# An AdaLN block on one core: the roundings of queries and keys in slots 0 and 1, the query reads ahead of the value reads, the result store one slot later, and the drain and the final inputs in another order

## The chip, the core and the metric

One Trainium2 chip, one of its cores. The metric is the device time of one execution in microseconds (us); a kernel's time is the median of its runs. The core has five engines that run side by side: TensorE (PE in the rows; its weight loads are PEld), VectorE (DVE), ScalarE (ACT), GpSimd (POOL), and SyncE (SP), which here only issues transfers. Each engine runs its own instructions in program order and waits on semaphores for the others. Transfers are carried by 16 DMA engines, whoever issued them.

## The reference

`x` is 32 batches of 256 tokens of 128 features, float32. One block:

```
mod = silu(c) @ wmod -> sa, ca, ga, sb, cb, gb   (ga, gb: sign kept, |.| at least 0.25)
h = layernorm(x) * (1 + ca) + sa
q, k, v = h @ W.T + b, each RESHAPED (b, s, e) -> (b, 16 heads, 256, 8): no transpose
scores = where(-128 <= j - i < 128, q k^T, 0) * 8**-0.5 ; probs = softmax(scores)
x = x + ga * (probs @ v, heads back to features)
h = layernorm(x) * (1 + cb) + sb
gate = softmax(h @ w_gate.T), the 2 best of 8 experts per token, by their gate values
x = x + gb * sum over them of gate * (gelu(h @ W1 + b1) @ W2 + b2)
```

Scores outside the window are 0, not minus infinity, so they still count in the softmax.

## The kernel before

**Attention** works on chunks of two batches; there are 16 chunks. A chunk has 8 slots, a slot takes four heads of one batch, so there are 128 slots (`GROUPS`), written out one after another for every engine (`over_groups`), with 15 more slots in which the pipeline empties (the drain). In the code `G` is the slot's number, `T` its chunk, `s` the slot in the chunk (0 to 7), and `j` or `g % GB` the slot in the batch (0 to 3). What one slot does belongs to several groups of heads at once: PE makes the scores of group G (`scores`, L1399 and L1402), the shifted queries of G-1 (L1450, L1453), the shifted scores of G-2 (L1414) and the weighted values of G-3 (L1435). DVE takes the row maxima of G (`maxima`, L993, four a slot, then `nshift`, L1045). ACT takes the exponentials of G-2 (L1233). POOL zeroes what lies outside the window (L702, L704). The four scores of a slot go through two PSUM banks in turn, so `scores(2)` waits until DVE has read the maxima of `scores(0)`: when DVE stands still, PE does soon after.

Between these, each chunk prepares later ones:

- x of chunk T+3 is loaded into `x_in` (SP, `load_x_at`, L422) and read by DVE in slot 5 (`layer_stats`, L822; it waits for the load). `layer_mean` follows in slot 6, POOL takes the power -1/2 in slot 7 (`layer_power`, L629 and L631), DVE makes `mean_off` from it (`layer_offset`, L832) in slot 0 of the next chunk, behind its first maxima, and ACT normalises four tiles (`normalise`, L1198) in slots 0, 1, 2 and 4.
- queries and keys of chunk T+2 are projected in slots 4 to 6, flattened by ACT in slots 5 (keys) and 6 (queries) (`flatten`, L1186), written to DRAM (`write_flat`, L449) and read back in another layout (`read_compact`, L456, four transfers of 64 KB each for keys and for queries). In the next chunk ACT rounds them to a high part (`round_high`, L1192: keys in slot 0, queries in slot 2), DVE makes the low part (`remainder`, L848: keys at the end of slot 1, queries at the end of slot 3), SP writes both to DRAM (`write_image`, L469: keys in slot 2, queries in slot 4) and reads them into `k_diag` (`read_keys`, L477, slot 4) and `q_pack` (`read_queries`, L484, slot 5), four transfers of 192 KB each.
- values go the same way through DRAM; `load_v` (L443, slot 4) reads them in two transfers of 128 KB, in pieces of 8 numbers (32 bytes).

SP issues all of this in one queue, in the order of the code. What waits there holds up all that stands behind it.

**Per batch** POOL finishes x after attention (L764 to L773, `x_new`, semaphore `s_fin`), SP stores it to `x_mid` (L568, at `g % GB == 1`), the layer norm and the routing of the second half follow, and POOL scatters the rows of a batch to their experts' regions with four indirect DMAs (L724: two at `g % GB == 1`, two at `g % GB == 2`).

**The experts** then take 72 steps of 256 rows. SP loads the rows (`tile_load`, L589, four ahead), PE turns and multiplies them, ACT takes the GELU and scales, POOL scatters the result to `y_token` (L786). Behind the first four loads SP issues sixteen loads of the final x (`fin_x`, L596, 256 KB each). **At the end** the two parts of every token are added and written out.

## Time and profile before

| what | us |
|---|---|
| median of 3 runs (lowest, highest) | 1182.74 (1179.04, 1188.64) |
| the profiled execution, its own time | 1185.57 |
| its span | 1183.6 |
| set-up | 0 to 45 |
| attention, 128 slots | 45 to 790: 745.0, PE busy 670.7, granted PE clock 0.95 |
| drain | 790 to 842: 52.0, PE busy 16.7, POOL 36.4 |
| 72 expert steps | 842 to 1137: 295.0, PE busy 282.7, DMA share 0.29 |
| final sums and output | 1137 to 1183.6: 46.6, DMA share 0.75 |

Over the whole span PE is busy 86%, DVE 61%, ACT 58%, POOL 60%. The profile is of one execution on the one core; times are us from the span's start. A row of the timeline has the start, the duration, the engine, the line, the operation and its tiles, and in brackets the time for which the engine stood idle before it and what ended that. A clock of 1.00 is 2.4 GHz, 0.50 is 1.2 GHz.

### The profile page before, as it was taken

The page shows a single profiled execution, that of the slowest core. Times are in us where ns is not written, and L with a number is a line of the kernel's source. Part 1 is how long each engine was busy: PE and PEld are TensorE (multiplying, and loading weights), DVE is VectorE, ACT ScalarE, POOL GpSimd, SP SyncE. Part 2 cuts the span into 40 slices and gives each one's busy share as a digit, 9 for nine tenths or more (in the row PEclk, how much of TensorE's full clock was granted, in tenths as well). Part 3 has the DMA queues.
Part 4 walks back from the last instruction along what each step waited for, and adds up shares of the span by engine and source line. Part 5 has one row for each costly group of instructions (what it writes and reads, how often), then busy time and mean ns, then how long its engine had stood idle before and what let it go on. Part 6 is the DMA issues. An engine that isn't in the chain of part 4 may idle for free.

```text
span 1183.6 us, 26492 instructions
## 1 busy us (share of the span) xinstructions
PE 1016.0 (86%) x7939; PEld 789.9 (67%) x7939; DVE 719.8 (61%) x2383; ACT 688.6 (58%) x1715; POOL 716.0 (60%) x991
## 2 busy tenths in 40 slices
PE   4388798898989988989889899992489999999967
PEld 2366576676666766767667677771379988888942
DVE  3356576776676767757767677762645555555525
ACT  3167575676766766767767677772235555555510
POOL 9125376686766866767768677777335555555530
PEclk9589898999988989989999999996689999999989
DMA  3779765747567466475674675511532222222238
GB/s 88 163 166 243 159 126 138 142 129 146 122 152 145 121 120 148 135 152 110 158 149 126 121 151 151 90 37 36 183 99 66 68 71 65 69 69 65 62 127 322
DMA packets 334587, 147.72 MB, mean 125 GB/s; under 512 B 212650, under 2 KB 298228, under 8 KB 334484
## 3 DMA queue, kind: packets, MB, share of 16 engines
q1 hardware_dynamic: 323284, 124.24, 46.7%
q0 software_dynamic: 8704, 17.97, 4.5%
q10 hardware_dynamic: 2496, 4.23, 0.9%
q8 instruction: 53, 0.87, 0.3%
q14 instruction: 50, 0.41, 0.1%
HBM read 81.06 MB, written 65.26 MB: 124 GB/s over the span
## 4 chain that ended last, share of the span: by engine, by line
POOL 39%; issue 30%; DMA 12%; PE 8%; DVE 4%; SPq 3%; ACT 1%; DVEq 1%; POOLq 1%; ACTq 0%
POOL x_expert L724 10%; DMA y_token<-y_out,dest 7%; POOL probs L704 7%; POOL probs L702 5%; POOL o_tmp L734 2%; POOL rstd L638 2%; POOL h2f L769 2%; POOL h_rows L750 2%; POOL x_res L773 2%; POOL h2f L746 2%; PE pO L1567 2%; DMA fin_y<-y_token 2%; POOL h2f L764 2%; POOL y_token L786 1%; ACT y_out L1313 1%
## 5 line engine op out<-in xcount | busy, mean ns | idle before, releaser
L786 POOL DMA_INDIRECT y_token<-y_out,dest x144 | 155.1, 1077 | 146.3 <-issue 78.5
L993 DVE TENSOR_REDUCE row_max<-pS1a 128x2 f32<-128x512 f32 x256 | 174.7, 682 | 69.3 <-PE pS1a L1402 68.7
L702 POOL TENSOR_SCALAR_AFFINE_SELECT probs<-probs 128x512 f32<-128x512 f32 x128 | 92.7, 724 | 203.4 <-ACT probs L1233 202.2
L993 DVE TENSOR_REDUCE row_max<-pS1b 128x2 f32<-128x512 f32 x256 | 174.1, 680 | 47.7 <-PE pS1b L1402 46.8
L1399 PE MATMUL pS1a<-k_diag,q_pack 128*128 128x256 f32 x512 | 135.7, 348 | 62.5 <-DVE row_max L993 45.0
L1233 ACT ACTIVATE probs<-pS2a 128x512 f32<-128x512 f32 x256 | 153.4, 599 | 54.9 <-PE pS2a L1414 50.4
L1233 ACT ACTIVATE probs<-pS2b 128x512 f32<-128x512 f32 x256 | 155.0, 606 | 30.5 <-PE pS2b L1414 30.2
L1399 PEld LDWEIGHTS pS1a<-k_diag,q_pack 128*128 128x128 f32 x512 | 82.4, 200 | 115.6 <-DVE row_max L993 59.4
L724 POOL DMA_INDIRECT x_expert<-h_rows,row_i x128 | 131.7, 1029 | 35.5 <-issue 35.5
L1567 PEld LDWEIGHTS pO<-w_ring,hidT 128*128 128x128 f32 x1152 | 138.8, 195 | 19.0 <-issue 17.7
L1567 PE MATMUL pO<-w_ring,hidT 128*128 128x128 f32 x1152 | 146.5, 281 | 4.9 <-DVE y_sum L1149 4.9
L1435 PE MATMUL pO<-probs,v_slot 128*32 128x256 f32 x2048 | 145.8, 405 | 0.1
L1414 PE MATMUL pS2b<-q_shift,k_diag 128*128 128x256 f32 x512 | 127.4, 331 | 4.0 <-ACT probs L1233 1.2
L1399 PE MATMUL pS1b<-k_diag,q_pack 128*128 128x256 f32 x512 | 115.6, 308 | 16.5 <-DVE row_max L993 16.0
L1414 PE MATMUL pS2a<-q_shift,k_diag 128*128 128x256 f32 x512 | 122.5, 321 | 2.7 <-ACT probs L1233 2.7
L1313 ACT ACTIVATE y_out<-y_sum,row_gate 128x128 f32<-128x128 f32 x144 | 50.0, 394 | 126.8 <-DVE y_sum L1149 126.8
L1399 PEld LDWEIGHTS pS1b<-k_diag,q_pack 128*128 128x128 f32 x512 | 81.2, 196 | 39.0 <-DVE row_max L993 26.6
L1435 PEld LDWEIGHTS pO<-probs,v_slot 128*32 128x32 f32 x2048 | 55.4, 113 | 52.7 <-issue 20.5
L704 POOL TENSOR_SCALAR_AFFINE_SELECT probs<-probs 128x512 f32<-128x512 f32 x128 | 90.4, 706 | 0.0
L1238 ACT ACTIVATE q_shift<-pB 128x256 fp32r<-128x256 f32 x128 | 49.3, 385 | 69.5 <-PE pB L1453 69.2
L1414 PEld LDWEIGHTS pS2b<-q_shift,k_diag 128*128 128x128 f32 x512 | 81.8, 200 | 7.4 <-ACT probs L1233 6.0
L1116 DVE COPY w_ring<-experts 128x1156 f32 x72 | 55.5, 771 | 49.0 <-PE pO L1567 35.3
(219 smaller groups left out, 2169.4 us busy)
## 6 DMA issues: line engine op xcount, KB each, us to landing
images<-high SPq DMA_DIRECT2D x64, 256.0 KB, 2.3
k_diag<-images SPq DMA_DIRECT2D x64, 192.0 KB
q_pack<-images SPq DMA_DIRECT2D x64, 192.0 KB
xs<-x_expert SPq DMA_DIRECT2D x72, 130.0 KB, 2.4
flats<-flat SPq DMA_DIRECT2D x32, 256.0 KB, 6.2
compact<-flats SPq DMA_DIRECT2D x128, 64.0 KB, 2.8
images<-low SPq DMA_DIRECT2D x32, 256.0 KB, 2.1
fin_y<-y_token SPq DMA_DIRECT2D x16, 512.0 KB, 5.5
```

The lines of the kernel that those rows point to most:

```text
L702: pool.affine_select(out=pr[:, :, P:2 * P], in_=pr[:, :, P:2 * P], compare_op=ALU.is_ge, fill=0.0, base=0, pattern=[[0, HG], [-1, P]], cha ...
L704: pool.affine_select(out=pr[:, :, 2 * P:3 * P], in_=pr[:, :, 2 * P:3 * P], compare_op=ALU.is_ge, fill=0.0, base=-1, pattern=[[0, HG], [1, P]],
L724: pool.indirect_dma_start(x_expert[:, :], bass.IndirectOffsetOnAxis(ap=row_i[:, b, k, e:e + 1], axis=0), h2_rows[:, b, e, k, :], None).the ...
L786: pool.indirect_dma_start(y_token[:, :], bass.IndirectOffsetOnAxis(ap=dest[:, (u - 1) % SU, k:k + 1], axis=0), y_out[:, (u - 1) % 2, k, :] ...
L993: dve.tensor_reduce(row_max[:, g % 2, h, :], pS1[h % 2][:, :].rearrange("p (k j) -> p k j", k=NBLK), AX_X, ALU.max).then_inc(s_red, 1)
L1116: dve.tensor_copy(w_ring[:, r, :], experts[:, bass.ds(e, 1), :].rearrange("p o n -> p (o n)")).then_inc(s_w, 1)
L1233: act.activation(probs[:, g % 2, h, :], pS2[h % 2][:, :], ACT.Exp).then_inc(s_exp, 1)
L1313: act.activation(y_out[:, q, k, :], y_sum[:, q, k, :], ACT.Copy, scale=row_gate[:, (u - 1) % SU, k:k + 1]).then_inc(s_yout, 1)
L1399: pe.matmul(pS1[h % 2][:, k * S:(k + 1) * S], q_pack[:, par, s, k * P:(k + 1) * P], k_diag[:, par, h, s, :], start=(k == 0), stop=False, s ...
L1414: last = pe.matmul(pS2[h % 2][:, k * S:(k + 1) * S], k_diag[:, g2 // CG, h, g2 % CG, k * P:(k + 1) * P], q_shift[:, g % 2, :], start=True, ...
L1435: last = pe.matmul(pO[SLOT * h:SLOT * h + SLOT, 0:S], v_slot[:, g3 // CG, k, g3 % CG, h, :], probs[:, (g - 3) % 2, h, k * S:(k + 1) * S], ...
L1567: last = pe.matmul(pO[:, k * E:(k + 1) * E], hidT[:, q, c, k * P:(k + 1) * P], w, start=(c == 0), stop=(c == HC - 1))
```

## The change

Seven edits, all of order:

1. The queries are rounded by ACT in slot 1 instead of 2, their low part is made by DVE in slot 2 instead of 3, and SP writes the queries' image and reads `k_diag` in slot 3 instead of 4.
2. `read_queries` follows `read_keys` at once, in slot 3, ahead of `load_v` and of the load of x; before, it stood behind both.
3. DVE's `layer_offset` goes from behind the first maxima of slot 0 to the end of slot 0. ACT normalises two tiles in slot 2 and one in slot 3 instead of one each in slots 0, 1 and 2; the last stays in slot 4.
4. The store of `x_mid` goes from `g % GB == 1` to `g % GB == 2`.
5. POOL's scatter becomes a function at the end of the slot. While groups remain the order on POOL stays; in the drain all four scatters of a batch are issued at `g % GB == 0`.
6. In the drain ACT copies the masses (`o_mask`) ahead of the second layer norm instead of behind it.
7. The sixteen loads of `fin_x` are issued two by two behind the loads of expert tiles 4 to 11, instead of all at once behind the first four.

```diff
-                if soon and s == 4:
+                if soon and s == 3:
                     write_image(T + 1, 1)
                     read_keys(T + 1, 1 - par)
+                    read_queries(T + 1, 1 - par)
+                if soon and s == 4:
                     load_v(T + 1, 1 - par)
-                if soon and s == 5:
-                    read_queries(T + 1, 1 - par)
+                if farther and s == 4:
+                    load_x_at(T + 3, 1 - par)
                 if ahead and s == 5:
                     store_v(T + 2)
-                if farther and s == 4:
-                    load_x_at(T + 3, 1 - par)
...
-            for t in range(CHUNKS):
-                sp.dma_start(fin_x[:, t, :, :], x_mid_wide[t]).then_inc(s_fx, 16)
             sp.wait_ge(s_pv, GROUPS)
             for half in range(2):
                 for u in range(SU):
                     tile_load(1 + half, u)
+                    for t in range(2 * (SU * half + u), 2 * (SU * half + u) + 2):
+                        sp.dma_start(fin_x[:, t, :, :], x_mid_wide[t]).then_inc(s_fx, 16)
...
+                if G < GROUPS and g % GB in (1, 2) and live(GB * it + g // GB - 4, NB):
+                    scatter_rows(GB * it + g // GB - 4, g % GB - 1)
+                if G >= GROUPS and g % GB == 0 and live(GB * it + g // GB - 4, NB):
+                    for k in range(NBLK):
+                        scatter_rows(GB * it + g // GB - 4, k)
...
-                if ahead and not first and s == 0:
-                    layer_offset(T + 2)
...
-                if first and s == 1:
-                    layer_offset(2)
-                if soon and s in (1, 3):
-                    remainder(T + 1, s // 2)
+                if ahead and s == (1 if first else 0):
+                    layer_offset(T + 2)
+                if soon and s in (1, 2):
+                    remainder(T + 1, s - 1)
...
-                if soon and s in (0, 2):
-                    round_high(T + 1, s // 2)
+                if soon and s in (0, 1):
+                    round_high(T + 1, s)
...
-                if first and s == 2:
-                    normalise(2, 0, [0, 1])
-                if ahead and not first and s in (0, 1):
-                    normalise(T + 2, par, [s])
                 if ahead and s == 2:
+                    normalise(T + 2, par, [0, 1])
+                if ahead and s == 3:
                     normalise(T + 2, par, [2])
```

SP in slots 3 to 5 of a chunk, from the write of the queries' image to the store of the values (`v_rows`). Before:

```order
L469 DMA images<-high 128x512 [waits s_q,s_hiq]
L469 DMA images<-high 128x512
L469 DMA images<-low 128x512 [waits s_loq]
L477 DMA k_diag<-images 24x4x512 [waits s_s2,s_diag1,s_imgk]
L477 DMA k_diag<-images 24x4x512 x3
L443 DMA v_slot<-v_rows 128x32x8 [waits s_vst,s_mk,s_pv]
L443 DMA v_slot<-v_rows 128x32x8
L422 DMA x_in<-in_L_attn_x_dram 128x4x128 [waits s_xn]
L484 DMA q_pack<-images 24x4x512 [waits s_qs,s_imgq]
L484 DMA q_pack<-images 24x4x512 x3
```

and now:

```order
L469 DMA images<-high 128x512 [waits s_q,s_hiq]
L469 DMA images<-high 128x512
L469 DMA images<-low 128x512 [waits s_loq]
L477 DMA k_diag<-images 24x4x512 [waits s_s2,s_diag1,s_imgk]
L477 DMA k_diag<-images 24x4x512 x3
L484 DMA q_pack<-images 24x4x512 [waits s_qs,s_imgq]
L484 DMA q_pack<-images 24x4x512 x3
L443 DMA v_slot<-v_rows 128x32x8 [waits s_vst,s_mk,s_pv]
L443 DMA v_slot<-v_rows 128x32x8
L422 DMA x_in<-in_L_attn_x_dram 128x4x128 [waits s_xn]
```

The four query reads went from behind the load of x to ahead of the value reads; `s_loq`, for which the low image waits, now comes a slot earlier.

DVE in slot 0 of a chunk (`row_max` are the four maxima). Before:

```order
L993 TENSOR_REDUCE row_max<-pS1a 128x2 [waits s_s1]
L918 CAST row_i<-row_f 128x4 [waits s_rowf]
L931 TENSOR_TENSOR h_rows<-top_exp,gate_inv 128x2x2 [waits s_ginv]
L832 SCALAR_TENSOR_TENSOR mean_off<-mean_var,rstd 128x4 [waits s_rstd]
L993 TENSOR_REDUCE row_max<-pS1b 128x2 [waits s_s1]
```

and the end of that slot now:

```order
L1039 RECIPROCAL rden<-o_rows 128x32 [waits s_f2]
L997 TENSOR_REDUCE row_max<-pS1b 128x2 [waits s_s1]
L1047 SCALAR_TENSOR_TENSOR nshift<-row_max,nfloor 128x4x2 [waits s_earg,s_qs,s_red]
L836 SCALAR_TENSOR_TENSOR mean_off<-mean_var,rstd 128x4 [waits s_rstd]
L997 TENSOR_REDUCE row_max<-pS1a 128x2 [waits s_s1]
```

`mean_off`, which waits for POOL's power (`s_rstd`), stands behind the last maxima of the slot instead of ahead of its second.

POOL in the first slots of the drain, from the finished x of batch 30 to the masses. Before:

```order
L773 TENSOR_TENSOR x_res<-h2f,x_res 128x256 [waits s_st0,s_f4]
L702 AFFINE_SELECT probs<-probs 128x4x128 [waits s_exp]
L704 AFFINE_SELECT probs<-probs 128x4x128
L724 DMA x_expert<-h_rows,row_i 65536x130 [waits s_dup,s_gate,s_row]
L724 DMA x_expert<-h_rows,row_i 65536x130
L636 TENSOR_SCALAR var_eps<-mean_var 128x2 [waits s_n2,s_aggr2]
L638 TENSOR_TENSOR rstd<-var_eps,minus_half 128x2 [waits s_rstd2]
L724 DMA x_expert<-h_rows,row_i 65536x130 x2
L734 TENSOR_TENSOR o_tmp<-o_mask,e_shift 128x144 [waits s_e,s_mkcp]
```

and now:

```order
L771 TENSOR_TENSOR x_res<-h2f,x_res 128x256 [waits s_st0,s_f4]
L697 DMA x_expert<-h_rows,row_i 65536x130 [waits s_dup,s_gate,s_row]
L697 DMA x_expert<-h_rows,row_i 65536x130 x3
L711 AFFINE_SELECT probs<-probs 128x4x128 [waits s_exp]
L713 AFFINE_SELECT probs<-probs 128x4x128
L635 TENSOR_SCALAR var_eps<-mean_var 128x2 [waits s_n2,s_aggr2]
L637 TENSOR_TENSOR rstd<-var_eps,minus_half 128x2 [waits s_rstd2]
L732 TENSOR_TENSOR o_tmp<-o_mask,e_shift 128x144 [waits s_e,s_mkcp]
```

All four scatters now stand ahead of the last two window selects and of the power.

## Rows read from the trace of the kernel before

**Rows 1.** Waits, all engines: waiting, line, waited for; us in total, times, longest.

```profile
DVE stats L822 <- DMA x_in<-in_L_attn_x_dram: 53.1, 13, 7.8
...
DVE mean_off L832 <- POOL rstd L631: 19.2, 15, 2.3
```

**Rows 2.** Timeline of PE: start of L1450 in slots 6 and 7, chunks 8 and 13.

```profile
466.87 0.36 PE L1450 MATMUL pB<-q_pack,ident_r 128*128 128x256 f32 x1
...
476.51 0.56 PE L1450 MATMUL pB<-q_pack,ident_r 128*128 128x256 f32 x1
...
703.08 0.36 PE L1450 MATMUL pB<-q_pack,ident_r 128*128 128x256 f32 x1
...
708.26 0.38 PE L1450 MATMUL pB<-q_pack,ident_r 128*128 128x256 f32 x1
```

**Rows 3.** Windows: length, busy time of five engines, PE clock, DMA share, GB/s.

```profile
279.00:282.00 3.00, 1.70 (x14) 1.27 (x16) 2.97 (x17) 0.88 (x2) 0.25 (x1) 1.00 1.04 220
...
474.00:477.00 3.00, 3.00 (x23) 1.64 (x22) 1.74 (x11) 1.18 (x4) 2.14 (x4) 0.50 0.94 279
```

**Rows 4.** Timeline of SP, slots 4 and 5 of chunk 8 (start, us of issue).

```profile
455.54 0.32 SPq L469 DMA_DIRECT2D images<-low  x1
...
458.13 6.42 SPq L443 DMA_DIRECT2D v_slot<-v_rows  x2
464.59 2.90 SPq L422 DMA_DIRECT2D x_in<-in_L_attn_x_dram  x1
467.59 1.67 SPq L484 DMA_DIRECT2D q_pack<-images  x4
```

**Rows 5.** Timeline of DVE, chunk 4, then slots 2, 3 and 5 of chunk 8.

```profile
278.57 0.87 DVE L822 BATCH_NORM_STATS2 stats<-x_in 128x6 f32<-128x128 f32 x4 [3.07 <-DMA x_in<-in_L_attn_x_dram]
...
449.61 0.17 DVE L1045 SCALAR_TENSOR_TENSOR nshift<-row_max,nfloor 128x8 fp32r<-128x8 f32 x1
...
454.45 1.06 DVE L848 TENSOR_TENSOR low<-compact,high 128x512 fp32r<-128x512 f32 x1
...
470.48 0.87 DVE L822 BATCH_NORM_STATS2 stats<-x_in 128x6 f32<-128x128 f32 x4 [3.89 <-DMA x_in<-in_L_attn_x_dram]
```

**Rows 6.** Windows of 1 us, slot 3 of chunk 8 (columns as in Rows 3).

```profile
452.00:453.00 1.00, 1.00 (x8) 0.83 (x7) 1.00 (x6) 1.00 (x3) 0.86 (x1) 1.00 0.00 0
```

**Rows 7.** Timeline of PE: start of L1450 in slots 0 and 1, chunks 9 and 14.

```profile
481.69 0.36 PE L1450 MATMUL pB<-q_pack,ident_r 128*128 128x256 f32 x1
...
487.45 0.39 PE L1450 MATMUL pB<-q_pack,ident_r 128*128 128x256 f32 x1
...
713.18 0.36 PE L1450 MATMUL pB<-q_pack,ident_r 128*128 128x256 f32 x1
...
717.48 0.38 PE L1450 MATMUL pB<-q_pack,ident_r 128*128 128x256 f32 x1
```

**Rows 8.** Timeline of ACT, slot 0 of chunk 14.

```profile
717.69 1.11 ACT L1192 CAST high<-compact 128x512 fp32r<-128x512 f32 x1 [1.62 <-DMA compact<-flats]
```

**Rows 9.** Timeline of POOL in the drain.

```profile
809.57 1.07 POOL L724 DMA_INDIRECT x_expert<-h_rows,row_i  x1 [0.20 <-issue]
...
811.93 0.82 POOL L734 TENSOR_TENSOR o_tmp<-o_mask,e_shift 128x144 f32<-128x144 f32 x2
```

**Rows 10.** Timeline of SP at the first expert steps.

```profile
844.72 8.75 SPq L596 DMA_DIRECT2D fin_x<-x_mid  x16
```

**Rows 11.** Timeline of PE at the fifth expert tile and behind it.

```profile
861.08 0.69 PE L1535 MATMUL pB<-ident,xs 128*128 128x128 f32 x2 [3.79 <-DMA xs<-x_expert]
...
863.27 3.36 PE L1567 MATMUL pO<-w_ring,hidT 128*128 128x128 f32 x16
...
868.42 1.95 PE L1567 MATMUL pO<-w_ring,hidT 128*128 128x128 f32 x16
```

**Rows 12.** Chain of waits in order of time: a late and an ordinary landing.

```profile
877.79 6.29 DMA y_token<-y_out,dest
...
920.38 2.53 DMA y_token<-y_out,dest
```

More of the change, by code:

```diff
@@ L553, in slot @@
                     B = GB * it + g // GB - 2
+                    apart(sp, s_fin, B + 1)
+                    sp.dma_start(rows_of(x_mid_tok, B).rearrange("b p k e -> p (b k) e"),
+                                 x_new[:, B_par(g), :, :]).then_inc(s_st[B_par(g)], 16)
                     apart(sp, s_h2, B)
@@ L689, in _, with scatter_rows @@
             clear_keys(1)
+            def scatter_rows(B, k):
+                b = B % 2
+                if k == 0:
+                    apart(pool, s_row, B + 1)
+                    apart(pool, s_gate, B + 1)
+                    apart(pool, s_dup, B + 1)
+                for e in range(TOPK):
+                    pool.indirect_dma_start(x_expert[:, :], bass.IndirectOffsetOnAxis(ap=row_i[:, b, k, e:e + 1], axis=0),
+                                            h2_rows[:, b, e, k, :], None).then_inc(s_sc, 16)
             def slot(it, g):
@@ L714, in slot @@
                     batch_power(GB * it + g // GB - 2)
-                if g % GB in (1, 2) and live(GB * it + g // GB - 4, NB):
-                    B, b = GB * it + g // GB - 4, (g // GB) % 2
-                    if g % GB == 1:
-                        apart(pool, s_row, B + 1)
-                        apart(pool, s_gate, B + 1)
-                        apart(pool, s_dup, B + 1)
-                    k = g % GB - 1
-                    for e in range(TOPK):
-                        pool.indirect_dma_start(x_expert[:, :], bass.IndirectOffsetOnAxis(ap=row_i[:, b, k, e:e + 1], axis=0),
-                                                h2_rows[:, b, e, k, :], None).then_inc(s_sc, 16)
                 if g % GB == 3 and live(GB * it + g // GB - 1, NB):
@@ L1233, in exponentials, with copy_masses @@
                     act.activation(probs[:, g % 2, h, :], pS2[h % 2][:, :], ACT.Exp).then_inc(s_exp, 1)
+                def copy_masses():
+                    act.wait_ge(s_mk, batch + 1)
+                    after(act, s_f1, NBLK * (batch - 1))
+                    act.copy(o_mask[:, b4, :, :, :].rearrange("p k h v -> p (k h v)"),
+                             pB[:, 0:NBLK * H * NV]).then_inc(s_mkcp, 1)
                 if live(G - 1, GROUPS):
@@ L1253, in slot @@
                     exponentials(1)
+                if live(G - 4, GROUPS) and j == 3 and G >= GROUPS:
+                    copy_masses()
                 if j == 3 and live(B - 2, NB):
@@ L1270, in slot @@
                     modulate(T + 2)
[L1271 to L1272 removed]
+                if soon and s in (0, 1):
+                    round_high(T + 1, s)
                 if ahead and s in (5, 6):
                     flatten(T + 2, s - 5)
[L1275 to L1279 removed]
+                if live(G - 4, GROUPS) and j == 3 and G < GROUPS:
+                    copy_masses()
                 if live(G - 2, GROUPS):
                     exponentials(3)
[L1282 to L1285 removed]
                 if ahead and s == 2:
+                    normalise(T + 2, par, [0, 1])
+                if ahead and s == 3:
                     normalise(T + 2, par, [2])
```

9 lines of the change are left out of this document (removed).

## The prediction, written before the changed kernel was run

> **What bounds the kernel now.** I read the waits first, then the timelines around the longest of them. DVE waits 53.1 us in thirteen waits for the load of x [rows 1]: in every chunk but the last three it comes to slot 5 and the tile that it has to read has not landed. That is the costliest wait of attention, since PE is held with it: from the L1450 of slot 6 to that of slot 7 chunk 8 takes 476.51 - 466.87 = 9.64 us, and chunk 13, the first without such a load, 708.26 - 703.08 = 5.18 us, with the same PE work [rows 2]. The excess, 4.46 us, is more than DVE's wait of 3.89 us in that chunk [rows 5]. The windows tell why: behind the stall of chunk 8 PE has a granted clock of 0.50 (1.2 GHz) for three us, while behind chunk 4's wait of 3.07 us the clock stays at 1.00 (2.4 GHz) [rows 3, 5]. So a wait costs 4.46 / 3.89 = 1.15 times itself at the usual length, 53.1 x 1.15 = 61 us in all, and about itself where it is shorter than 3 us.
>
> The second wait is `mean_off` on POOL's power [rows 1], 19.2 us in fifteen; the first two belong to the set-up, thirteen to slot 0 of chunks 1 to 13. From L1450 of slot 0 to that of slot 1 chunk 9 takes 5.76 us and chunk 14, which has no such wait, 4.30 us [rows 7].
>
> **Edits 1 and 2, the load of x.** Why is it late? On SP, the value reads keep the queue busy for 6.42 us from 458.13, and only then, at 464.59, is x issued; DVE gets it at 470.48, 12.35 us after the value reads began [rows 4, 5]. The value reads stand behind the low image of the queries, whose write is issued at 455.54, right behind DVE's subtraction (454.45, 1.06 us) at the end of slot 3 [rows 4, 5]. Now that subtraction comes at the end of slot 2. The last operation of that slot on DVE is `nshift` at 449.61 [rows 5], so the subtraction would start at about 449.7, 4.75 us earlier, and the low image with it. But the four query reads now stand between, 1.67 us of issue, and a few tenths go on waiting for the image to land: 4.75 - 1.67 - 0.13 = 2.95 us that the value reads and x gain. The value reads also wait for PE and POOL work of slot 3, which is done by then, and SP has nothing else to wait for.
>
> The waits shrink by 13 x 2.95 = 38.4 us to 14.7 us; the shortest, about 3.1 us, all but goes. What is left is short, so by chunk 4 it costs itself and no clock: 61 - 14.7 = 46 us gained. The bounds: 16 us, if the transfers and not the issue set the landing (first rival), and 61 us, if x is in time everywhere.
>
> In slot 3 the DMA engines are idle (share 0.00 in the window from 452) [rows 6], so I charge the query reads, 4 x 192 KB, only with their issue time. A rule speaks for less: the Trainium skill ("DMA: Bandwidth & Descriptors", Bandwidth, Measured) has 1 MB take 6.15 us, 341 GB/s. By an estimate at that rate the reads take 2.3 us instead of 1.67, x gains 2.3 us, and the result is some 8 us higher; no row of this trace shows these reads alone.
>
> **Edit 1 on the other engines.** ACT's rounding of the queries (1.1 us, as that of the keys [rows 8]) moves to slot 1, where one normalisation leaves. It stands between the third and the fourth exponential, as it did in slot 2. POOL and PE want the fourth exponential at the next slot only. I take 0; the bound is all of it, 1.1 x 14 = 15 us. DVE's subtraction delays the first maxima of slot 3 by under 1 us; DVE waits there for PE and POOL anyhow. 0.
>
> **Edit 3.** `mean_off` at the end of slot 0 finds the power ready, since it was ready 1.3 us after the first maxima. The wait goes, and nothing takes its place: chunk 14 shows the slot without it. (5.76 - 4.30) x 13 = 19 us, less 1 since the waits of the first chunks are in other company: 18 us. Lower bound 0, if another wait of the slot ends just as late.
>
> **Edit 4.** In slot 5 SP no longer stops at the store of x_mid before the keys' flat write. That advances the chain flat write, read back, rounding. It is late today only in a few chunks: 1.62 us in slot 0 of chunk 14 [rows 8]. I take 2 us.
>
> **Edits 5 and 6, the drain.** Two scatters take 811.93 - 809.57 = 2.36 us of POOL [rows 9]. They now stand ahead of the last window selects and of the power, so what waits for these comes that much later, in two of the batches; before, ACT's normalisation ran beside them. Against it POOL reaches the masses without them. Between -1 and +5 us; I take +2. The early copy of the masses helps nobody, POOL is the later one.
>
> **Edit 7.** The sixteen loads of fin_x keep SP for 8.75 us [rows 10], so tile 4 is late: PE stands 3.79 us and then has a slow clock, 3.36 us for work that takes 1.95 [rows 11]. Tile 4 now goes first: 3.8 + 1.4 = 5 us, up to 6. Against it 512 KB run beside the scatters of eight steps. A scatter beside another load took 6.29 us to land instead of 2.53 [rows 12], and steps follow each other through these landings. I take a gain of 3 us, between +6 and -9 (four such late landings, less what is saved).
>
> **Sum.** -46 - 18 - 2 + 2 - 3 = -67 us. The profiled execution took 1185.6 us, 2.8 above the median of the runs. 1185.6 - 67 = 1118.6, less 2.8: **1116 us**. This case's own range is 1100 to 1132.
>
> **The rivals.**
>
> *Transfers set the landing of x, not SP.* While DVE waits the DMA share is 1.04 at 220 GB/s [rows 3]. If the queue is full from the image to x, the query reads ahead of x cost 786 KB / 220 GB/s = 3.5 us, x gains 4.75 - 3.5 = 1.25 us, thirteen times 16 us, and the clock stays low in some chunks. 1185.6 - 16 - 18 - 2 + 2 - 3 = 1149, 1146 by the median. For: the value reads are 8192 pieces of 32 bytes and hold SP by themselves. Against: the idle engines of slot 3 [rows 6].
>
> *A new wait, and slower.* The queries' rounding in slot 1 waits for the queries' read back (`s_cinq`), one slot earlier than today. ACT then holds the fourth exponential, POOL and PE behind it. To undo the 67 us it has to wait 67 / 13 / 1.15 = 4.5 us in every chunk. If the read back came 6.3 us too late, the length of a late landing [rows 12], it would cost 6.3 x 1.15 x 13 = 94 us: 1116 + 94 = 1210 us. For: the chunk gets shorter, and in chunk 14, behind the short chunk 13, even the keys' rounding waited [rows 8]. Against: it waited 1.62 us a slot earlier, edit 4 frees SP just there, and the reads of the queries follow the keys' directly.
>
> *Slot 0 keeps its length*, as another wait stands behind that for the power. 1116 + 18 = 1134 us. For: DVE also waits for POOL in this slot. Against: chunk 14.
>
> *The spread loads slow the scatters* at their full price: 1116 + 12 = 1128 us.
>
> *The change does nothing*: x lands as late as before relative to DVE, as the whole chain moves with the slots. 1183 us. It needs edits 1 and 2 to cancel exactly.
>
> **Chances.** Forecast 0.60, transfers 0.15, slot 0 0.10, scatters 0.07, slower 0.04, nothing 0.04. The likeliest gives the time, 1116 us. The range goes up to the transfers' case, 1150, and down to 1098, where x is in time everywhere; that leaves the last two cases and the tails out. The measurement tells 1% (12 us) from no change. Faster by more than that: the first four cases, 0.92; within it 0.04; slower 0.04.
>
> **What will show it.** DVE's waits for x: about 15 us in all instead of 53, and the value reads begun 3 us earlier against slot 4. The slot 6 to 7 distance near 6 us and a clock of 1.00 behind it. The wait for the power gone from slot 0, the distance there near 4.3 us. No stall of PE at the fifth tile. Attention over at about 723 instead of 790, the drain 2 us longer, the expert steps 3 us shorter. Waits of ACT's rounding for `compact` in slot 1 would be what makes the prediction wrong, or a wait for x that stays over 2.5 us.

## The result, and the profile after the change

The changed kernel takes **1200.5 us** (median of 4, 1198.0 to 1202.8), the kernel before 1184.0 us beside it (1179.0 to 1188.6): ratio 1.014, 95% interval 1.009 to 1.019. It is slower by 1.4%, where 1116 us and "faster" were forecast.

The profiled execution took 1201.9 us (span 1199.9) against 1185.6. By stages, from PE's rows: the last slot of attention begins at 808.5 us instead of 793.0 (+15.5); the drain, from there to PE's first transposed tile, takes 56.5 instead of 50.2 us (+6.3); from that tile to the last expert matmul 283.0 instead of 290.0 (-7.0); the rest 51.9 instead of 50.4 (+1.4, rounded). That is the whole +16.3.

Slot by slot of attention, from the start of PE's `pB<-q_pack` of one slot (L1450 before, L1455 after) to the next, in us. The first two rows are chunk 8, the last two sum chunks 0 to 13:

| slot | 0 | 1 | 2 | 3 | 4 | 5 | 6 | 7 |
|---|---|---|---|---|---|---|---|---|
| before | 5.76 | 5.09 | 5.01 | 5.14 | 5.80 | 6.10 | 9.64 | 5.18 |
| after | 5.64 | 5.16 | 5.85 | 4.92 | 5.80 | 7.03 | 8.66 | 4.90 |
| sum before | 74.5 | 73.5 | 72.8 | 72.4 | 81.2 | 85.1 | 134.3 | 70.2 |
| sum after | 72.8 | 71.2 | 82.4 | 69.5 | 81.5 | 95.7 | 132.2 | 70.4 |

Slots 6 and 0, where 64 us were to be gained, give 4; slots 2 and 5, charged with nothing, cost 20. The waits of the changed kernel (engine, line, releaser: total us, times, longest):

```profile
DVE stats L826 <- DMA x_in<-in_L_attn_x_dram: 48.7, 13, 11.5
DVE stats L859 <- POOL x_res L771: 42.5, 31, 5.0
POOL h_rows L748 <- DMA x_expert<-h_rows,row_i: 38.3, 13, 3.5
PE pB L1455 <- DVE nshift L1047: 28.6, 39, 1.6
DVE rden L1039 <- POOL o_rows L737: 23.8, 15, 3.3
ACT high L1194 <- DMA compact<-flats: 21.8, 4, 17.9
```

The wait for x is nearly what it was [rows 1]. That for the power in slot 0 is gone, and `rden` waits for POOL in its stead (10.3 us in 16 before). New are `h_rows`, which must not be overwritten before the scatter of the batch before has landed, and PE's for `nshift` (3.1 us in 7 before).

**Why x is as late.** SP's queue around slot 4 of chunk 8, which begins on PE at 461.44 (start, duration, line, transfer, count):

```profile
457.48 0.32 SPq L469 DMA_DIRECT2D images<-low  x1
457.91 1.64 SPq L477 DMA_DIRECT2D k_diag<-images  x4
459.65 1.69 SPq L484 DMA_DIRECT2D q_pack<-images  x4
461.45 9.66 SPq L443 DMA_DIRECT2D v_slot<-v_rows  x2
471.15 2.91 SPq L422 DMA_DIRECT2D x_in<-in_L_attn_x_dram  x1
```

The value reads begin with slot 4 and not 3.2 us behind it, as forecast. But they take 9.66 us to issue instead of 6.42 [rows 4], and x is issued 9.7 us into slot 4, where it was 9.6. Over chunks 2 to 12 the value reads start 2.7 to 3.2 us into slot 4 before and -0.1 to 1.1 after, x 9.0 to 10.1 before and 9.0 to 10.3 after.

**Slot 5.** POOL and DVE in chunk 8. `h_rows` starts 3.00 us late, so the selects, `x_res` and DVE's statistics of it follow late, and PE's slot ends 0.9 us later than in chunk 8 before:

```profile
464.11 0.73 POOL L744 TENSOR_TENSOR h2f<-h2f,cs_all 128x256 f32<-128x256 f32 x1
467.84 0.73 POOL L748 TENSOR_TENSOR h_rows<-h2f,cs_all 128x256 f32<-128x256 f32 x1 [3.00 <-DMA x_expert<-h_rows,row_i]
471.70 0.73 POOL L771 TENSOR_TENSOR x_res<-h2f,x_res 128x256 f32<-128x256 f32 x1
...
472.47 0.49 DVE L859 BATCH_NORM_STATS2 stats<-x_res 128x6 f32<-128x128 f32 x2 [1.79 <-POOL x_res L771]
476.76 0.87 DVE L826 BATCH_NORM_STATS2 stats<-x_in 128x6 f32<-128x128 f32 x4 [2.55 <-DMA x_in<-in_L_attn_x_dram]
```

**Slot 2.** Its end in chunk 8, DVE and then POOL. `nshift` takes 1.08 us, where it took 0.17 [rows 5]: it starts while POOL's first select runs and ends with the second one.

```profile
455.38 1.08 DVE L1047 SCALAR_TENSOR_TENSOR nshift<-row_max,nfloor 128x8 fp32r<-128x8 f32 x1
456.38 1.07 DVE L852 TENSOR_TENSOR low<-compact,high 128x512 fp32r<-128x512 f32 x1
...
455.21 0.64 POOL L711 TENSOR_SCALAR_AFFINE_SELECT probs<-probs 128x512 f32<-128x512 f32 x1
455.79 0.64 POOL L713 TENSOR_SCALAR_AFFINE_SELECT probs<-probs 128x512 f32<-128x512 f32 x1
456.40 1.08 POOL L635 TENSOR_SCALAR var_eps<-mean_var 128x2 f32<-128x2 f32 x1
```

Before, `nshift` of that slot began at 449.61 and the select behind it:

```profile
449.72 0.63 POOL L702 TENSOR_SCALAR_AFFINE_SELECT probs<-probs 128x512 f32<-128x512 f32 x1 [0.97 <-ACT probs L1233]
```

### The profile page after: what moved, and what is told of

The parts are those of the page before. It is cut to its first block, busy times and chain, and to the rows that moved or that the text cites. A ratio compares the mean times of both kernels' runs of the same rounds, so it can differ in the third digit from the quotient of the medians.

```text
span 1199.9 us, 26479 instructions
## 1 busy us (share of the span) xinstructions
PE 1015.9 (85%) x7939; PEld 789.5 (66%) x7939; DVE 727.9 (61%) x2383; ACT 686.7 (57%) x1715; POOL 706.6 (59%) x991
## 4 chain that ended last, share of the span: by engine, by line
POOL 37%; issue 29%; DMA 21%; PE 5%; DVE 3%; SPq 3%; POOLq 1%; ACT 0%; DVEq 0%; ACTq 0%
POOL x_expert L697 9%; DMA x_expert<-h_rows,row_i 8%; DMA y_token<-y_out,dest 8%; POOL probs L711 6%; POOL probs L713 5%; POOL y_token L790 3%; POOL rstd L637 2%; POOL h_rows L748 2%; POOL h2f L767 2%; POOL x_res L771 2%; DMA fin_y<-y_token 2%; POOL h2f L762 1%; POOL var_eps L635 1%; POOL o_tmp L732 1%; SPq L443 1%
## 5 line engine op out<-in xcount | busy, mean ns | idle before, releaser
L790 POOL DMA_INDIRECT y_token<-y_out,dest x144 | 148.5, 1031 | 145.9 <-DVE row_gate L1135 76.0
L997 DVE TENSOR_REDUCE row_max<-pS1b 128x2 f32<-128x512 f32 x256 | 174.2, 680 | 46.2 <-PE pS1b L1407 43.2
L711 POOL TENSOR_SCALAR_AFFINE_SELECT probs<-probs 128x512 f32<-128x512 f32 x128 | 89.8, 702 | 182.8 <-ACT probs L1235 182.5
L1440 PE MATMUL pO<-probs,v_slot 128*32 128x256 f32 x2048 | 147.5, 409 | 10.1 <-issue 9.9
L1572 PE MATMUL pO<-w_ring,hidT 128*128 128x128 f32 x1152 | 142.7, 277 | 7.3 <-DVE y_sum L1151 7.3
L1419 PEld LDWEIGHTS pS2b<-q_shift,k_diag 128*128 128x128 f32 x512 | 81.5, 200 | 6.6 <-ACT probs L1235 6.0
L1419 PEld LDWEIGHTS pS2a<-q_shift,k_diag 128*128 128x128 f32 x512 | 81.3, 200 | 3.7 <-ACT probs L1235 3.3
```

Source lines behind the costliest of these rows:

```text
L711: pool.affine_select(out=pr[:, :, P:2 * P], in_=pr[:, :, P:2 * P], compare_op=ALU.is_ge, fill=0.0, base=0, pattern=[[0, HG], [-1, P]], cha ...
L790: pool.indirect_dma_start(y_token[:, :], bass.IndirectOffsetOnAxis(ap=dest[:, (u - 1) % SU, k:k + 1], axis=0), y_out[:, (u - 1) % 2, k, :] ...
L997: dve.tensor_reduce(row_max[:, g % 2, h, :], pS1[h % 2][:, :].rearrange("p (k j) -> p k j", k=NBLK), AX_X, ALU.max).then_inc(s_red, 1)
L1419: last = pe.matmul(pS2[h % 2][:, k * S:(k + 1) * S], k_diag[:, g2 // CG, h, g2 % CG, k * P:(k + 1) * P], q_shift[:, g % 2, :], start=True, ...
L1440: last = pe.matmul(pO[SLOT * h:SLOT * h + SLOT, 0:S], v_slot[:, g3 // CG, k, g3 % CG, h, :], probs[:, (g - 3) % 2, h, k * S:(k + 1) * S], ...
L1572: last = pe.matmul(pO[:, k * E:(k + 1) * E], hidT[:, q, c, k * P:(k + 1) * P], w, start=(c == 0), stop=(c == HC - 1))
```

## The experiments

Times are medians; each ratio is to the kernel before on the same chip, with its 95% interval. "Slot" values are those of PE as above, median of chunks 2 to 12.

**The parts of the change by themselves.**

`e12_only`, on the kernel before, with SP's order of the change in slots 3 to 5 and:

```
-                if soon and s in (1, 3):
-                    remainder(T + 1, s // 2)
+                if soon and s in (1, 2):
+                    remainder(T + 1, s - 1)
...
-                if soon and s in (0, 2):
-                    round_high(T + 1, s // 2)
+                if soon and s in (0, 1):
+                    round_high(T + 1, s)
```

> The kernel before with edits 1 and 2 alone (query rounding and subtraction a slot earlier; query image and reads ahead of the value reads). Theory A (these two edits hold the whole loss: the value reads find the query reads still in the queue and take 9 to 10 us to issue, and the scatter of rows lands so late that POOL's h_rows waits some 35 to 40 us in all): 1195 to 1202 us, the wait of DVE for x near 48 to 52 us in all, slot 5 near 7 us, slot 2 near 5.85 us. Theory B (slot 2 and slot 5 grow because edit 3 puts two normalisations into slot 2): 1180 to 1186 us, slot 2 at 5.0 us. The forecast on record would want 1184 - 46 = 1138 us.

1192.9 us, ratio 1.011 (1.005 to 1.016). Slot 2 5.85 us, slot 5 7.23, slot 6 8.79; `h_rows` waits 36.5 us, DVE for x 46.2. Time and wait for x lie 2 us below theory A's ranges, the slots where it has them: the loss of attention comes with these two edits, and the gain forecast for them is absent.

`e3_only`, on the kernel before:

```
-                if ahead and not first and s == 0:
-                    layer_offset(T + 2)
...
+                if ahead and s == (1 if first else 0):
+                    layer_offset(T + 2)
...
-                if ahead and not first and s in (0, 1):
-                    normalise(T + 2, par, [s])
                 if ahead and s == 2:
+                    normalise(T + 2, par, [0, 1])
+                if ahead and s == 3:
                     normalise(T + 2, par, [2])
```

> The kernel before with edit 3 alone (mean_off at the end of slot 0, three normalisations in slots 2 and 3). Theory A: slot 0 keeps 5.6 to 5.8 us, as DVE's reciprocal there waits for POOL's o_rows instead (near 24 us in all, 10 before); slot 2 stays at 5.0 us; 1180 to 1184 us. Theory B (two normalisations in slot 2 lengthen it by 0.8 us in 13 chunks): 1190 to 1195 us. The forecast on record would want slot 0 at 4.3 us and 1184 - 18 = 1166 us.

1183.5 us, 1.002 (0.999 to 1.006). Slot 0 5.61, slot 2 5.30 us (5.00 before), `rden` waits 27.3 us. Edit 3 alone gives 0.15 us in slot 0 and gives it back in slot 2.

`end_only`: edits 5, 6 and 7 as in the change. `e5_only`: edit 5 alone, `scatter_rows` behind the other POOL work:

```
+                if G < GROUPS and g % GB in (1, 2) and live(GB * it + g // GB - 4, NB):
+                    scatter_rows(GB * it + g // GB - 4, g % GB - 1)
+                if G >= GROUPS and g % GB == 0 and live(GB * it + g // GB - 4, NB):
+                    for k in range(NBLK):
+                        scatter_rows(GB * it + g // GB - 4, k)
```

> The kernel before with edits 5, 6 and 7 alone (scatters of the drain behind the other POOL work, masses copied earlier, the loads of fin_x spread). From the changed kernel's stages: the drain 6 us longer (from 50 to 56 us between the last attention slot and the first tile), the expert steps 7 us shorter (290 to 283): 1182 to 1185 us. If the drain's 6 us come from what attention leaves behind there and not from edits 5 and 6, the drain stays at 50 us and the time is 1176 to 1178 us. Attention's slots as in the kernel before, slot 5 at 6.1 us.

> The kernel before with edit 5 alone: the scatters of the drain (and of the slots) behind the other POOL work, four at a time. The drain took 50.2 us in the kernel before and 56.2 us with edits 5, 6 and 7. Theory A (POOL issues four scatters in a row, stands 5 us for the queue among them, and only then does the selects for which PE and ACT wait): drain 56 us, 1183 + 6 = 1188 us. Theory B (the early copy of the masses, edit 6, is what costs): drain 50 to 51 us, 1182 us.

1180.2 us, 1.001 (0.997 to 1.004), and 1189.8 us, 1.006 (1.002 to 1.009). The drain takes 56.2 and 56.3 us; 49.7 to 50.2 in every kernel without edit 5. So edit 5 costs 6.2 us, and edit 6 nothing that is seen. The expert steps take 283.1 and 285.8 us. Over all kernels here they take 285.2 to 290.2 us without edit 7 (nine profiles, mean 287.4) and 279.6 to 283.9 with it (nine, mean 282.5): it gives 4.9 us. The changed kernel's drain on POOL:

```profile
817.09 1.08 POOL L697 DMA_INDIRECT x_expert<-h_rows,row_i  x1 [0.17 <-issue]
823.16 0.96 POOL L697 DMA_INDIRECT x_expert<-h_rows,row_i  x1 [4.99 <-issue]
...
826.68 0.64 POOL L711 TENSOR_SCALAR_AFFINE_SELECT probs<-probs 128x512 f32<-128x512 f32 x1
...
833.45 0.83 POOL L732 TENSOR_TENSOR o_tmp<-o_mask,e_shift 128x144 f32<-128x144 f32 x2 [4.56 <-ACT o_mask L1240]
```

Four scatters in a row, with a stand of 4.99 us among them, hold the last selects until 826.68, 9.6 us from the first scatter's start, and then POOL waits 4.56 us for the masses, for which ACT and PE needed those selects. Before, it went from scatters to masses at 811.93 without a wait [rows 9].

**What the query reads cost.** `a_qback`, on the changed kernel:

```
                 if soon and s == 3:
                     write_image(T + 1, 1)
                     read_keys(T + 1, 1 - par)
-                    read_queries(T + 1, 1 - par)
...
+                if soon and s == 5:
+                    read_queries(T + 1, 1 - par)
```

> The changed kernel with the four query reads moved back behind the value reads and x (slot 5). Theory A (the query reads ahead fill the queue: the value reads then take 9.7 us to issue instead of 6.4, and the scatter lands too late for h_rows): value reads back at 6 to 7 us of issue, x some 4 us earlier against slot 4 (query reads 1.7 us, backlog 2 to 3 us), DVE's waits for x down from 49 to 10 us or less, slot 6 from 8.7 to 5.2 to 6 us, h_rows' waits from 38 us to under 10, slot 5 at 6.1 us: 1200 - 35 - 11 = 1150 to 1160 us. Theory B (the scatter and the values delay each other whatever stands ahead): h_rows' waits and slot 5 stay, 1165 to 1175 us.

1146.7 us, 0.969 (0.964 to 0.974): 54 us less than with the reads ahead. Chunk 8 on SP, whose slot 4 begins at 428.72, and two waits:

```profile
426.94 6.94 SPq L443 DMA_DIRECT2D v_slot<-v_rows  x2
433.92 2.89 SPq L422 DMA_DIRECT2D x_in<-in_L_attn_x_dram  x1
436.92 1.67 SPq L484 DMA_DIRECT2D q_pack<-images  x4
```

```profile
POOL h_rows L749 <- DMA x_expert<-h_rows,row_i: 26.8, 13, 2.6
DVE stats L827 <- DMA x_in<-in_L_attn_x_dram: 15.2, 7, 7.9
```

x is issued 5.2 us into slot 4 instead of 9.7. Of these 4.5 us the reads' own issue is 1.8 and the longer value reads are 2.7. Slot 6 is 5.18 us in nine of the fourteen chunks and slot 5 6.09. `h_rows` still waits 26.8 us, where under 10 was expected, so the query reads make only a part of that wait; but in chunk 8 it is 1.92 us instead of 3.00, and slot 5 no longer grows with it. Slot 2 stays at 5.85 us.

`x_early`, on the kernel before, leaves everything in place but x:

```
+                if farther and s == 3:
+                    load_x_at(T + 3, 1 - par)
...
-                if farther and s == 4:
-                    load_x_at(T + 3, 1 - par)
```

> The kernel before with one edit of mine: the load of x is issued in slot 3, ahead of the query image, the key reads and the value reads, where the queue is idle; nothing else moves. Theory A (the wait for x sets slot 6 and nothing stands behind it): the waits for x gone, slot 6 at 5.2 us instead of 9.6 in all thirteen chunks, 13 x 4.4 = 57 us less: near 1127 us, at least 1122 with the clock. Theory B (the queue is full from the image to the values whatever the order, and values or queries land later by what x takes): a new wait of PE for the values or POOL for the scatters, half of the gain or less, 1155 us or more.

1143.1 us, 0.969 (0.964 to 0.973). DVE waits for x no more, slot 6 is 5.18 us in all thirteen chunks, and its sum falls from 134.3 to 71.6 us: the 61 us that the prediction named as the ceiling are there. Of them attention keeps 41.8, so slot 6 is as theory A has it, and the time lies between the two theories. The rest comes back at a place that I had named as a rival:

```profile
ACT high L1192 <- DMA compact<-flats: 51.6, 17, 18.1
```

This was 27.4 us in 7. ACT's rounding of the keys now comes to slot 0 before the read back has landed; slot 1 sums to 83.0 us, 9.5 more. Another 4.6 us come in slot 7, where chunk 1 alone takes 11.15 us (4.89 before) beside the loads of the experts' weights.

**What lengthens slot 2.** `round_only`, on the kernel before:

```
-                if soon and s in (0, 2):
-                    round_high(T + 1, s // 2)
+                if soon and s in (0, 1):
+                    round_high(T + 1, s)
```

> The kernel before with the rounding of the queries alone moved from slot 2 to slot 1 on ACT; DVE's subtraction stays at the end of slot 3, SP's order as before. Theory A (slot 2 grew to 5.85 us since ACT without the rounding releases POOL's selects ahead of nshift, which then waits through both): nshift 1.04 us in slot 2, slot 2 at 5.6 to 5.85 us, 13 x 0.8 = 10 us more, 1190 us. Theory B (it is the subtraction at the end of slot 2 that makes room for nothing: the selects, the power behind them and DVE's mean_off of the batch): slot 2 at 5.0 us, slot 3 at 5.15 us, 1182 us.

1186.8 us, 1.003 (1.001 to 1.005). Slot 2 is 5.85 us, as in the changed kernel, by the place of one ACT instruction. DVE, then POOL, chunk 8:

```profile
447.57 1.05 DVE L1045 SCALAR_TENSOR_TENSOR nshift<-row_max,nfloor 128x8 fp32r<-128x8 f32 x1
...
447.35 0.65 POOL L702 TENSOR_SCALAR_AFFINE_SELECT probs<-probs 128x512 f32<-128x512 f32 x1
447.94 0.64 POOL L704 TENSOR_SCALAR_AFFINE_SELECT probs<-probs 128x512 f32<-128x512 f32 x1
```

Without 1.1 us of rounding before it, ACT's fourth exponential ends earlier, POOL's selects start ahead of `nshift`, and it lasts through both. The 10 us expected in all did not come: in chunks 0 to 13 slots 1 and 3 are 6.5 us shorter, slot 6 is 2.8 shorter, slot 2 is 11.3 longer.

`a_nm`, on the changed kernel, makes the selects of slot 2 wait:

```
                     apart(pool, s_exp, HG * (G - 1))
+                    if s == 2 and live(G, GROUPS):
+                        apart(pool, s_nm, G + 1)
```

> The changed kernel with one wait more: in slot 2 of each chunk POOL's window selects wait for DVE's nshift of that slot. Theory A (slot 2 grew from 5.00 to 5.85 us because ACT, rid of the query rounding, releases POOL's select before nshift starts, and nshift then lasts through both selects, 1.04 us in place of 0.17): nshift 0.17 us, slot 2 at 5.0 to 5.1 us, 13 x 0.8 = 10 us less, 1190 us. Theory B (DVE's own work in slot 2 sets its length, the overlap is a by-product): slot 2 stays at 5.8 us and the time at 1200 us.

1182.7 us, 1.002 (0.999 to 1.004), 18 us less than without this wait (15 by the two ratios), more than expected and in part elsewhere. Slot 2 is 4.94 us, but slot 3 6.01:

```profile
443.53 0.17 DVE L1049 SCALAR_TENSOR_TENSOR nshift<-row_max,nfloor 128x8 fp32r<-128x8 f32 x1
443.61 1.09 DVE L854 TENSOR_TENSOR low<-compact,high 128x512 fp32r<-128x512 f32 x1
...
443.84 1.30 POOL L713 TENSOR_SCALAR_AFFINE_SELECT probs<-probs 128x512 f32<-128x512 f32 x1 [0.51 <-DVE nshift L1049]
...
446.77 0.16 DVE L871 SCALAR_TENSOR_TENSOR mean_off<-mean_var,rstd 128x2 f32<-128x2 f32 x1 [1.19 <-POOL rstd L637]
```

The select now starts at 443.84 beside the query subtraction and takes 1.30 us, twice its time; the power behind it is late, and DVE's next `mean_off` waits 1.19 us for it. Either engine can be let ahead, the other pays within the slot. But x is issued 15.3 us behind the subtraction here and 14.8 after the change, whatever slots 3 and 5 take, so what they lose slot 6 gives back (6.0 us, from 8.7), and the 0.9 us of slot 2 remain, 10.8 us over chunks 0 to 13. Slots 3 to 6 together give some 4 us more (378.9 to 374.7), at a clock of 0.947 over the run instead of 0.936; no run isolates them.

**Why slot 0 keeps its length.** Three runs on `e3_only`. `late_power` has power and `mean_off` in slot 1:

```
-                if farther and s == 7:
-                    layer_power(T + 3)
+                if ahead and s == 1:
+                    layer_power(T + 2)
...
-                if ahead and s == (1 if first else 0):
+                if ahead and s == 1:
                     layer_offset(T + 2)
```

`e3_powend` leaves `mean_off` at the end of slot 0 and moves the call of `layer_power(T + 3)` in slot 7 behind the rest of that slot's POOL work. `e3_apart` is `e3_powend` with `mean_off` at the end of slot 1, by the last two changed lines of the diff above.

> The kernel before with edit 3 taken further: POOL's power of the layer moved from slot 7 to slot 1 and mean_off to the end of slot 1. Theory A (slot 0 kept its length since that power, 1.3 us, still stands ahead of o_tmp and o_rows on POOL, for which DVE's reciprocal waits): slot 0 at 4.3 to 4.5 us, 13 x 1.3 = 17 us less; slot 2 at 5.3 us as with edit 3 alone, 4 us more: 1168 to 1172 us. Theory B (o_rows itself, whatever stands ahead of it, sets slot 0): slot 0 stays at 5.6 us, 1183 us.

> The kernel before with edit 3, and POOL's power of the layer (1.3 us in slot 7) moved from ahead of o_tmp to the end of the slot's POOL work. In the run late_power slot 0 did fall to 4.31 us, but mean_off at the end of slot 1 waited for POOL and slot 2 took 7.7 us. Theory A (slot 0's second limit is o_rows behind that power): slot 0 at 4.3 to 4.6 us, slots 1 and 2 as with edit 3 alone (5.15 and 5.30): 13 x 1.2 = 15 us less than 1183, near 1168 us, up to 5 us given back in waits for compact. Theory B (the power, wherever it stands, holds POOL's selects of slot 0 and with them PE): slot 0 stays at 5.6 us or its 1.3 us turn up in slot 1: 1180 to 1186 us.

> The kernel before with edit 3, POOL's power of the layer at the end of slot 7's work, and DVE's mean_off at the end of slot 1, a whole slot behind the power. In e3_powend slot 0 fell to 4.31 us and slot 1 rose to 6.48, mean_off waiting for the power (24 us in all); in late_power the power stood in slot 1 and slot 2 paid. Theory A (those 1.3 us were only the wait for the power moved on, and with a slot between them nothing waits): slot 0 at 4.3, slot 1 at 5.1 to 5.2, slot 2 at 5.3 us; mean_off's wait gone; 13 x 1.3 = 17 us less, less what the rounding of the keys may wait for compact (up to 8 us): 1168 to 1175 us. Theory B (POOL itself is full over slots 7 to 1, and the selects of slot 1 are late whatever waits for the power): slot 1 stays near 6.4 us, 1183 us.

| | us | slot 0 | slot 1 | slot 2 |
|---|---|---|---|---|
| before | 1184 | 5.77 | 5.09 | 5.00 |
| e3_only | 1183.5 | 5.61 | 5.15 | 5.30 |
| late_power | 1202.1 | 4.31 | 5.14 | 7.73 |
| e3_powend | 1183.3 | 4.31 | 6.48 | 4.94 |
| e3_apart | 1191.4 | 4.31 | 6.49 | 5.01 |

Ratios of the last three: 1.016 (1.011 to 1.020), 1.000 (0.997 to 1.002), 1.008 (1.005 to 1.011). The 1.4 us move on to a later slot and never leave; the last two rows bear out theory B of `e3_powend`, that they turn up in slot 1. In `e3_apart` DVE no longer waits for the layer's power in attention, and slot 1 is as long as in `e3_powend`. In its chunk 8 POOL does the power ahead of slot 1's selects and `x_res`, and DVE waits for `x_res`:

```profile
436.11 0.21 POOL L629 TENSOR_SCALAR var_eps<-mean_var 128x4 f32<-128x4 f32 x1
436.40 1.04 POOL L631 TENSOR_TENSOR rstd<-var_eps,minus_half 128x4 f32<-128x4 f32 x1
...
440.92 0.49 DVE L856 BATCH_NORM_STATS2 stats<-x_res 128x6 f32<-128x128 f32 x2 [2.17 <-POOL x_res L771]
```

So it is not a wait for the power but POOL's work. The 8 us that `e3_apart` takes more than `e3_powend` are mostly in slot 2, which is 6.1 to 6.2 us in six of the chunks 2 to 13 and 5.0 in the others; the reason is open. `best3` takes the work out of the stretch, which only an early x allows. Its control is `x5`: `x_early` with edits 4 and 7 and `round_high` in slots 1 and 2. `best3` adds, on DVE and POOL:

```
+                if farther and s == 4:
+                    layer_stats(T + 3, 1 - par, (T + 3) // 2)
+                    layer_mean(T + 3)
...
+                if farther and s == 4:
+                    layer_power(T + 3)
```

(the latter behind `x_res`, the calls in slots 5, 6 and 7 removed.)

> The run x4 (x in slot 3, edits 4 and 7; 1131 us) with the rounding of the keys in slot 1 instead of slot 0, nothing else. Theory A (the rounding waits for compact in slot 0 only because it asks for it so early; a slot later it has landed): waits for compact down from 46 to about 20 us (those of the set-up and the last chunks), slot 1 at 5.1 to 5.2 us, 5 us less, 1126 us. Theory B (slot 1 then grows by the rounding itself, as the run best has its 6.76 us in part from there): slot 1 at 5.5 us or more, 1131 us or more.

> The run x5 with one thing more: since x is there early, its statistics and mean stand at the end of DVE's slot 4 and POOL's power behind x_res in slot 4, three slots earlier, where POOL has 1 to 2 us to spare; mean_off stays in slot 0. Theory A (the 1.46 us between slot 0 with and without the power are POOL's work itself, which POOL has no room for from slot 7 to slot 1): slots 0 and 1 together at 9.4 to 9.6 us instead of 10.85, the other slots unchanged, 12 x 1.4 = 17 us less than x5: about 1110 us. Theory B (something else than POOL's load sets slots 0 and 1): 10.8 us, no change from x5. If slot 5 or 6 grows by what slot 0 gives, POOL is full there too.

1123.5 us, 0.948 (0.943 to 0.953), and **1116.3 us, 0.942 (0.938 to 0.946)**. Slots 0 and 1 together go from 10.77 to 9.44 us. The windows of slot 0 of chunk 8, of `x5` and of `best3`, and of slot 5 of `best3` (window, length, busy time of PE, PEld, DVE, ACT, POOL, granted clock, DMA share, GB/s):

```profile
399.49:405.25 5.76, 4.54 (x44) 3.37 (x43) 4.11 (x10) 3.57 (x9) 5.44 (x10) 1.00 0.52 106
```

```profile
396.68:401.12 4.44, 4.44 (x44) 3.38 (x43) 4.07 (x10) 3.57 (x9) 4.19 (x9) 1.00 0.51 84
...
422.12:429.06 6.94, 6.36 (x50) 4.12 (x49) 5.04 (x18) 4.44 (x11) 4.48 (x8) 1.00 0.91 58
```

In `x5` POOL is busy for 5.44 of the 5.76 us, and PE for 4.54; without the power POOL has 4.19 us and PE fills the slot. Theory A holds for slots 0 and 1. But slot 5 grows from 6.09 to 6.94 us, 0.85 of the 1.33 us are given back, and the time falls by 7 us where 17 were expected. POOL is not full there: it is busy for 4.48 of the 6.94 us. DVE's statistics of x, which moved with the power, stand in that slot ahead of the maxima, and PE waits for these:

```profile
422.64 0.86 DVE L822 BATCH_NORM_STATS2 stats<-x_in 128x6 f32<-128x128 f32 x4
423.54 0.38 DVE L828 BATCH_NORM_AGGREGATE mean_var<-stats 128x2 f32<-128x6 f32 x4
...
424.55 0.51 PE L1398 MATMUL pS1a<-k_diag,q_pack 128*128 128x256 f32 x2 [0.58 <-DVE row_max L993]
```

No run moves the power without them, so for slot 5 this is read from the trace and not shown by a run.

**Towards a faster kernel.** `x4`: `x_early` with edits 4 and 7. `best`: `x4` with edit 3, the power as in `e3_powend`, the key rounding in slot 1, one `normalise` each in slots 1 and 2. `best2`: `best` with `mean_off` at the end of slot 1 and the first normalisations in slots 2 and 3.

> The kernel before with x issued in slot 3 as in the run x_early, and edits 4 and 7 with it. Theory A (x_early gave 24 us back in waits of the rounding for compact in slot 1, and the store of x_mid in slot 5, which stops the flat writes, is part of it): slot 1 from 5.5 down to 5.1 us in the chunks 3 to 13, 5 to 8 us less, and the expert steps 283 instead of 290 us: 1143 - 7 - 6 = 1130 us. Theory B (the read back is late by the transfers themselves and edit 4 does nothing): slot 1 as in x_early, 1137 us.

> A version of mine on the kernel before: x in slot 3 (x_early), edits 4 and 7, edit 3 with the power at the end of slot 7's POOL work, and the key rounding a slot LATER (slots 1 and 2 instead of 0 and 2), with one normalisation each in slots 1 and 2 and two more in 3 and 4. x4 took 1131 us with slot 0 at 5.75 and some 5 us of waits for compact. Theory A (slot 0's length is the power's place, and a later rounding of the keys takes the compact wait away): slot 0 at 4.3 us, slot 1 at 5.1 to 5.3 us: 1131 - 17 - 4 = 1110 us, up to 1118 if slot 2 stays at 5.3 us and more. Theory B (the shorter chunk makes the read back late again, and what slot 0 gives slots 1 and 2 take): 1125 to 1131 us.

> The version of 1125 us with mean_off at the end of slot 1 instead of slot 0 and the first normalisations in slots 2 and 3. There slot 1 took 6.76 us with 22 us of mean_off's waits. Theory A: slot 1 at 5.2 us, chunk 43.2 - 1.5 = 41.7 us, 12 x 1.5 = 18 us less: 1107 us; up to 1113 if slots 2 and 3 pay some tenths for the normalisations. Theory B (POOL is full there): slot 1 at 6.5 us or more, 1122 to 1128 us.

1131.1 us, 0.957 (0.952 to 0.961); 1125.1 us, 0.950 (0.946 to 0.954); 1134.5 us, 0.959 (0.956 to 0.962). Edit 4 gives attention 4.1 us (751.2 to 747.1) on top of `x_early`. `best` has slot 0 at 4.30 and slot 1 at 6.76 us, `best2` 4.31 and 6.67: the same trade again. `best2` is above even theory B's 1128 us; in every second chunk its slot 2 is 7.75 us instead of 5.0, a cost that neither theory has. `x5`, without edit 3, is faster than `best2`; from `best` it does not differ beyond the intervals. The key rounding in slot 1 makes the waits for `compact` fall from 46.5 to 3.4 us and slot 1 from 5.39 to 5.01 (`x4` to `x5`).

## Why the prediction was wrong, step by step

**Edits 1 and 2, -46 us forecast, -2 measured in slot 6, with +9.6 in slot 2 and +10.6 in slot 5.** The mechanism was seen rightly: x is late since SP is held, and x in time is worth 61 us. The step that failed is "so I charge the query reads, 4 x 192 KB, only with their issue time". The idle window [rows 6] told of the queue before the reads; the longer issue of the value reads shows that they fill it for what comes next. They cost x 4.5 us and not 1.8, and that is all that the earlier subtraction won (4.5 us against slot 4 in chunk 8, 4.75 forecast). The Trainium skill ("DMA: Bandwidth & Descriptors", Bandwidth, Measured) has 1 MB take 6.15 us in a transfer issued from GpSimd. By that time the four reads, three quarters of 1 MB, would take 4.6 us, an estimate with which the 4.5 us measured agree; the prediction's 2.3 us went by the row's 341 GB/s and are half of what the runs show.

The rival "transfers set the landing of x" had this mechanism, with 16 us left over; 2 were left over. Its price was too low, for its 220 GB/s were not read "while DVE waits": that window, 279 to 282 [rows 3], lies behind the wait, which ended at 278.57 [rows 5]. In the wait the rate was 173 GB/s (columns as in rows 3):

```profile
275.50:278.50 3.00, 2.37 (x20) 2.04 (x18) 0.00 (x1) 1.69 (x5) 2.51 (x4) 1.00 0.90 173
```

At 173 GB/s the 786 KB take 4.5 us and x gains 0.2 us, an estimate from one chunk that comes out as the runs did. Even so the rival would have missed slots 2 and 5, as neither it nor the forecast asked who else has transfers out: `h_rows` waits for the landing of POOL's scatters of slots 1 and 2. What of this wait the earlier value reads cause, and what the scatters themselves, no run separates.

**Edit 1 on the other engines, 0 forecast.** "I take 0" missed +9.6 us in slot 2, of which slot 3 gives 2.9 back. I looked for who waits for the moved instruction and not for who had been held back by it. `round_only` shows that the place of ACT's rounding is enough for it, and `a_nm` that slot 2 is short again once the selects wait for `nshift`, at the price of slot 3. The rows show one engine's instruction lasting through the other's. The Trainium skill ("SBUF — State Buffer", SBUF: two separate sides) says that a VectorE instruction with two inputs in SBUF and a GpSimd instruction that reads SBUF take a shared pair of ports as an exclusive lock, for the whole instruction, whichever starts first. `nshift` reads `row_max` and `nfloor`, and the trace agrees in that the later one is blocked: 1.05 against 0.17 us.

**Edit 3, -18 forecast, -1.7 measured.** "Nothing takes its place: chunk 14 shows the slot without it" failed. Chunk 14 has neither the wait nor the power. The comparison priced POOL's 1.3 us of work, and the edit moved only who waits for it. The rival "slot 0 keeps its length" (0.10, for 18 us) was the true one.

**Edit 4, -2:** small, as said, 4.1 us in `x4`. What it gave in the changed kernel is not shown: the waits for `compact` fall from 27.4 to 21.8 us and slot 1 gives 2.3 us, but `e12_only`, which lacks edit 4, has 21.1 us and gives 4.0 there. **Edits 5 and 6, +2 forecast, +6.3 measured,** outside the bounds of -1 to +5. The term was two scatters of 2.36 us; the selects stand behind four, with a stand of 5 us among them, 9.6 us in all. Nor is POOL "the later one" at the masses: it waits 4.56 us for ACT's copy. **Edit 7, -3 forecast, -7.0 measured here and -4.9 over all kernels:** the right way and more than forecast, and the fifth tile has no stall (PE's row of it carries no wait):

```profile
879.24 0.38 PE L1540 MATMUL pB<-ident,xs 128*128 128x128 f32 x2
```

**The rival on the slower side** (the queries' rounding waits for `compact`) did not occur in the changed kernel, but for 1.3 us in chunk 0, and the keys' rounding did wait once the chunk got short, in `x_early`. The slower result came from costs that had been set to nothing or near it: the filled queue, slot 2, slot 5 and the drain. The chances were at fault too: 0.92 for faster rested on one term of 46 us whose largest price was read from a window before the transfer existed.

What stays open: in the changed kernel chunks 0 and 1 are 5.7 us longer, mostly slot 6 (12.61 and 17.88 us against 9.09 and 13.56), beside the experts' weight loads; `a_qback` has 6.12 and 14.33 us there. And which of DVE and POOL gets ahead when a first select ends was not settled.

## What to carry to other kernels

A transfer put ahead of another can cost what it holds the queue for afterwards (here 4.5 us for 1.8 us of issue), and an idle window before it does not tell that; read the rate from the wait itself; move the load that is late rather than the chain before it, if its buffer is free earlier (here one line, 3% of the time). Before an instruction is moved away, ask what it has been holding back: taking 1.1 us of ACT's work out of slot 2 made that slot 0.85 us longer. A stretch that lacks a wait is evidence of its price only if it has the waited-for work; else the work is what was priced.
